# The change-over from convolution to attention, in two halves

### Which function is being tuned?

```python
# x: (8, 750, 80)
y = relu(einsum('blk,ok->blo', five_frames_of(x), W) + b)      # (8, 746, 128)
h = (y - mean(y, (0, 1))) * rsqrt(var(y, (0, 1)) + 1e-5) * gamma + beta
z = layernorm(h)                                                # over the 128 channels
h = h + softmax(z @ z.T) @ z                                    # each sequence by itself
n = layernorm(h)
out = h + haar_ffn(n)            # Haar bands, 64 -> 512 (gelu) -> 64 on the low band
```

### Which lines change?

The `bn_stats` of the first seven sequences (14 of 16) are aggregated as soon as they are there; mean and variance go into two further slots as the statistics of half the frames each, and the final aggregation reads these and the last two. In the change-over every block of `h_ch` is scaled, transposed and measured under its own semaphore count, in banks of PSUM chosen so that TensorE and VectorE use different ones; the odd half's moments, power, normalisation, transposes and copies come first. The fold product goes to another bank, and its copies on ScalarE behind those of h; the scaling of the second sequence's channels moves behind the copies of z. The filler products in the second place go from 20 to 14.

```diff
-WARM_NORM, WARM_Z = 6, 20
+WARM_NORM, WARM_Z = 6, 14
...
+        def h0_ps(i):
+            bank = bank03[:, i - NB, :] if i >= NB else bank03[:, NB, :] if i == 0 else bank67[:, i - 1, :]
+            return bank[:, 0:C]
...
 # GpSimd
-            pool.wait_ge(ln0_step, 4)
-            pool.tensor_tensor(ln_rstd[:, NT:], ln_var[:, NT:], minus_half[:, :], ALU.pow).then_inc(rstd0_ok, 1)
+            for par in (1, 0):
+                lo, hi = NT + NB * par, NT + NB * par + NB
+                pool.wait_ge(ln0_step, 5 if par == 1 else 11)
+                pool.tensor_tensor(ln_rstd[:, lo:hi], ln_var[:, lo:hi], minus_half[:, 0:NB], ALU.pow)\
+                    .then_inc(rstd0_ok, 1)
...
 # TensorE
+            pe.wait_ge(y_ok, 2 * B - 1)
             nc.tensor.matmul(fold_ps, interp2, fc1_t[:, :], start=True, stop=True).then_inc(fold_mm, 1)
...
+                pe.wait_ge(fc2_ok, 1)
+                for i, (ready, count) in ((3, (h_ch_odd_ok, 1)), (0, (h_ch_ok, 1)), (4, (h_ch_odd_ok, 2)),
+                                          (5, (h_ch_odd_ok, 3)), (1, (h_ch_ok, 2)), (2, (h_ch_ok, 3))):
+                    pe.wait_ge(ready, count)
+                    at = tile_cols(i)
+                    nc.tensor.transpose(h0_ps(i), h_ch[:, at:at + P], ident).then_inc(h0_tr, 1)
                 keep_warm(WARM_Z)
...
+                pe.wait_ge(h_ok, 1)
+                for j in range(NB):
+                    pe.wait_ge(z0_dve, j + 1)
+                    last = transpose_z0(NB + j)
+                last.then_inc(z0_odd_tr, 1)
+                pe.wait_ge(z0_act, 1)
+                transpose_z0(2)
+                for j in range(2):
+                    pe.wait_ge(z0_dve, NB + j + 1)
+                    last = transpose_z0(j)
+                last.then_inc(z_tr, 1)
...
 # ScalarE
+                for j in range(NB):
+                    cols = slice(P * j, min(P * j + P, NP))
+                    nc.scalar.activation(h_ch[:, cols], y[:, cols], ACT.Identity,
+                                         bias=bn_shift[:, :], scale=bn_scale[:, :]).then_inc(h_ch_ok, 1)
+                act.wait_ge(st0_ok, NB)
+                nc.scalar.activation(h[0][:, NB:NT, :], bank03[:, 0:NB, 0:C], ACT.Copy).then_inc(h_odd_ok, 1)
+                act.wait_ge(st0_ok, NT)
+                nc.scalar.activation(h[0][:, 0, :], h0_ps(0), ACT.Copy)
+                nc.scalar.activation(h[0][:, 1:NB, :], bank67[:, :, 0:C], ACT.Copy).then_inc(h_ok, 1)
                 act.wait_ge(fold_mm, 1)
                 nc.scalar.activation(fc1_hi[:, :], fold_ps, ACT.Copy, scale=2.0)
                 nc.scalar.activation(fc1_raw, fold_ps, ACT.Copy, scale=2.0).then_inc(folded_ok, 1)
...
+                act.wait_ge(off0_ok, 1)
+                nc.scalar.activation(z[0][:, 2, 0:C], h[0][:, 2, :], ACT.Identity,
+                                     bias=ln_off[:, 2:3], scale=ln_rstd[:, NT + 2:NT + 3]).then_inc(z0_act, 1)
+                act.wait_ge(z0_odd_tr, 1)
+                nc.scalar.activation(zt_hi[:, NPE:2 * NPE], zt0_ps[:, 1, :], ACT.Copy).then_inc(zt0_odd_ok, 1)
                 act.wait_ge(z_tr, 1)
+                nc.scalar.activation(zt_hi[:, 0:NPE], zt0_ps[:, 0, :], ACT.Copy).then_inc(zt_hi_ok, 1)
+                normalise_channels(1)
...
 # VectorE
+            dve.wait_ge(y_st, 2 * B - 2)
+            nc.vector.bn_aggr(bn_part[:, :], bn[:, 0:2 * B - 2, :].rearrange("p a s -> p (a s)")).then_inc(bn_early, 1)
...
-            nc.vector.bn_aggr(bn_mv[:, :], bn[:, :, :].rearrange("p a s -> p (a s)")).then_inc(bn_step, 1)
+            nc.vector.bn_aggr(bn_mv[:, :], bn[:, 2 * B - 2:, :].rearrange("p a s -> p (a s)")).then_inc(bn_step, 1)
...
+                stats(3, 1)
+                stats(4, 3)
+                stats(5, 4)
+                stats(0, 4)
+                moments(1, 0, NB)
+                stats(1, 5)
+                moments(1, 1, 2)
+                stats(2, 6)
+                moments(1, 2, 4)
+                moments(0, 0, NT)
+                moments(0, 1, 8)
+                moments(0, 2, 10)
+                dve.wait_ge(ln0_step, 12)
                 dve.wait_ge(rstd0_ok, 1)
+                dve.wait_ge(h_odd_ok, 1)
+                for j in range(NB):
+                    normalise(NB + j)
+                dve.wait_ge(rstd0_ok, 2)
+                nc.vector.scalar_tensor_tensor(ln_off[:, 2:3], ln_mean[:, NT + 2:NT + 3], -1.0, ln_rstd[:, NT + 2:NT + 3],
                                                ALU.mult, ALU.mult).then_inc(off0_ok, 1)
                 dve.wait_ge(h_ok, 1)
+                for j in range(2):
+                    normalise(j)
+                dve.wait_ge(zt0_odd_ok, 1)
+                nc.vector.tensor_tensor(zt_lo[:, NPE:2 * NPE], zt0_ps[:, 1, :], zt_hi[:, NPE:2 * NPE], ALU.subtract)\
+                  .then_inc(zt0_lo_ok, 1)
                 dve.wait_ge(zt_hi_ok, 1)
+                nc.vector.tensor_tensor(zt_lo[:, 0:NPE], zt0_ps[:, 0, :], zt_hi[:, 0:NPE], ALU.subtract)\
                   .then_inc(zt_lo_ok, 1)
```

More of the change, by code:

```diff
@@ L92, in tower_kernel @@
         y = sb("y", [C, (B - 1) * T + TPAD])
-        bn = sb("bn", [C, 2 * B, 6])
+        bn = sb("bn", [C, 2 * B + 1, 6])
+        bn_part = sb("bn_part", [C, 2])
         bn_mv = sb("bn_mv", [C, 2])
@@ L137, in tower_kernel @@
         wt_ps = bank03[:, 0:2, :].rearrange("p a (g c) -> p a g c", c=C)
-        fc1t_ps, fold_ps = bank03[:, 2, :], bank03[:, 3, :]
+        fc1t_ps, fold_ps = bank03[:, 2, :], bank45[:, 0, :]
         fc2t_ps = bank03[:, 0, 0:KC * CH]
@@ L145, in tower_kernel @@
         zt_ps = bank67[:, :, 0:NPE]
-        h0_ps = bank67[:, :, 0:NB * C].rearrange("p a (j c) -> p a j c", c=C)
+        def h0_ps(i):
+            bank = bank03[:, i - NB, :] if i >= NB else bank03[:, NB, :] if i == 0 else bank67[:, i - 1, :]
+            return bank[:, 0:C]
         zt0_ps = bank03[:, 2:4, 0:NPE]
@@ L184, in tower_kernel @@
         h_tr = sem("h_tr")
+        fc2_ok = sem("fc2_ok")
         h_ok = sem("h_ok")
[L187 to L191, removed]
+        h_ch_odd_ok, h0_tr = sem("h_ch_odd_ok"), sem("h0_tr")
+        st0_ok, ln0_step = sem("st0_ok"), sem("ln0_step")
+        rstd0_ok, h_odd_ok = sem("rstd0_ok"), sem("h_odd_ok")
+        z0_dve, z0_act = sem("z0_dve"), sem("z0_act")
+        off0_ok = sem("off0_ok")
+        z0_odd_tr, zt0_lo_ok = sem("z0_odd_tr"), sem("zt0_lo_ok")
+        zt0_odd_ok = sem("zt0_odd_ok")
+        bn_early = sem("bn_early")
         st2_ok = sem("st2_ok")
@@ L407, in start_attention @@
                 pe.wait_ge(x_lo_ok, B)
[L408 to L416, removed]
-                keep_warm(WARM_Z)
@@ new lines, in start_attention, with transpose_z0 @@
+                for i, (ready, count) in ((3, (h_ch_odd_ok, 1)), (0, (h_ch_ok, 1)), (4, (h_ch_odd_ok, 2)),
[3 more added lines that the diff above has]
+                    nc.tensor.transpose(h0_ps(i), h_ch[:, at:at + P], ident).then_inc(h0_tr, 1)
+                keep_warm(WARM_Z)
+                def transpose_z0(i):
+                    par, j = i // NB, i % NB
+                    rows = min(P, NPE - P * j)
+                    return nc.tensor.transpose(zt0_ps[:, par, P * j:P * j + rows], z[0][0:rows, i, 0:C],
+                                               ident[0:rows, 0:rows])
@@ L430, in transpose_h @@
+                pe.wait_ge(h_ok, 1)
[9 more added lines that the diff above has]
+                last.then_inc(z_tr, 1)
             def transpose_h(b):
-                pe.wait_ge(h_ch_ok, b + 1)
+                pe.wait_ge(h_ch_ok, b + NB)
@@ L442, in transpose_z @@
                 pe.wait_ge(h_ok, b + 1)
-                pe.wait_ge(z_ok, b + 1)
+                pe.wait_ge(z_ok, b)
                 for i in range(NT):
@@ L466, in scores @@
                 if ahead:
+                    pe.wait_ge(zt0_odd_ok, 1)
                     for par in range(2):
@@ L484, in attend @@
                     if isinstance(b, int) and b == 0:
-                        pe.wait_ge(y_ok, 2 * B)
+                        pe.wait_ge(folded_ok, 1)
                     else:
@@ L655, in _ @@
             nc.scalar.activation(fc1_t[:, :], fc1t_ps, ACT.Copy).then_inc(fct_ok, 1)
-            nc.scalar.activation(fc2_t[:, :, :], fc2t_ps.rearrange("p (k c) -> p k c", c=CH), ACT.Copy, scale=0.5)
+            nc.scalar.activation(fc2_t[:, :, :], fc2t_ps.rearrange("p (k c) -> p k c", c=CH), ACT.Copy, scale=0.5).then_inc(fc2_ok, 1)
             def normalise_channels(b):
-                act.wait_ge(h_tr, b)
+                if isinstance(b, int) and b == 1:
+                    act.wait_ge(h0_tr, NT)
+                else:
+                    act.wait_ge(h_tr, b - 1)
                 nc.scalar.activation(h_ch[:, :], y[:, bass.ds(b * T, TPAD)], ACT.Identity,
@@ L663, in copy_h @@
             def copy_h(b, u):
-                act.wait_ge(st2_ok, 2 * b)
+                act.wait_ge(st2_ok, 2 * b - 1)
                 if not (isinstance(b, int) and b < 2):
@@ L726, in start_attention @@
```

(77 more changed lines are left out.)

### What did one profiled run look like?

How to read it: one execution, slowest core, us unless ns; L and a number is a source line. 1 busy time by engine, 2 the same in 40 slices (tenths; PEclk the granted TensorE clock), 3 DMA queues, 4 the chain that set the end, 5 groups by cost and what they waited for, 6 DMA issues and landing times.

```text
span 212.8 us, 4276 instructions
## 1 busy us (share of the span) xinstructions
PE 204.0 (96%) x1429; PEld 166.0 (78%) x1429; DVE 136.9 (64%) x486; ACT 121.9 (57%) x208; POOL 4.5 (2%) x27
## 2 busy tenths in 40 slices
PE   7999999989899999999999999999999999999981
PEld 3899999964469869869879779779779689856650
DVE  1454334435363777868868868868868826499893
ACT  2553344336574278477487486496494598279430
POOL 2000000012200000000000000000000000000000
PEclk9999999999999999999999999999999999999999
DMA  5553420000000000000000000000000000004345
GB/s 142 133 115 79 114 63 0 0 0 0 3 3 0 0 3 0 2 3 0 0 0 0 0 0 0 0 0 0 0 0 0 3 2 0 0 0 150 131 136 163
DMA packets 14868, 6.62 MB, mean 31 GB/s; under 512 B 7912, under 2 KB 14792, under 8 KB 14856
## 3 DMA queue, kind: packets, MB, share of 16 engines
q1 hardware_dynamic: 14166, 5.82, 10.6%
q10 hardware_dynamic: 690, 0.65, 0.9%
HBM read 3.42 MB, written 3.06 MB: 30 GB/s over the span
## 4 chain that ended last, share of the span: by engine, by line
PE 91%; DVE 5%; issue 2%; POOL 1%; ACT 1%; DVEq 0%; ACTq 0%
PE bank L492 31%; PE bank L362 16%; PE bank L475 8%; PE bank L476 7%; PE bank L477 7%; PE bank L524 4%; PE bank L511 2%; PE bank L315 2%; PE bank L512 2%; PE bank L438 2%; PE bank L447 2%; PE bank L332 1%; PE bank L455 1%; PE bank L337 1%; PE bank L572 1%
## 5 line engine op out<-in xcount | busy, mean ns | idle before, releaser
L492 PE MATMUL bank<-z,e 128*128 128x129 f32 (+1 forms) x576 | 69.3, 276 | 0.0
L492 PEld LDWEIGHTS bank<-z,e 128*128 128x128 f32 (+1 forms) x576 | 67.3, 190 | 0.9
L675 ACT ACTIVATE e<-bank,shift_c 128x746 f32<-128x746 f32 x48 | 42.3, 883 | 25.5 <-PE bank L477 24.0
L476 PE MATMUL bank<-zt_lo,zt_hi 128*128 128x373 f16 x96 | 30.8, 321 | 0.2 <-DVE zt_lo L1003 0.2
L477 PE MATMUL bank<-zt_hi,zt_lo 128*128 128x373 f16 x96 | 30.8, 321 | 0.0
L475 PE MATMUL bank<-zt_hi 128*128 128x373 f16 x94 | 30.4, 323 | 0.2
L721 ACT ACTIVATE g<-bank,fc_bias 128x374 f32<-128x374 f32 x32 | 15.7, 573 | 11.0 <-PE bank L512 11.0
L636 ACT ACTIVATE y<-bank,bias_c 128x373 f32 (+1 forms) x16 | 9.1, 572 | 20.0 <-PE bank L362 20.0
L801 DVE BATCH_NORM_STATS2 bn<-y (+1 forms) x16 | 8.8, 548 | 18.0 <-ACT y L636 18.0
L689 ACT ACTIVATE n<-h,ln_off,ln_rstd 128x128 f32<-128x128 f32 x48 | 19.3, 487 | 0.0
L936 DVE TENSOR_SCALAR z<-h,ln_mean,ln_rstd 128x128 f32<-128x128 f32 x42 | 11.4, 343 | 10.3 <-ACT h L667 10.3
(11 more groups left out here) (139 smaller groups left out, 290.5 us busy)
## 6 DMA issues: line engine op xcount, KB each, us to landing
out<-r SPq DMA_DIRECT2D x7, 256.0 KB
xin<-in_x SPq DMA_DIRECT2D x8, 160.0 KB
out<-r SPq DMA_DIRECT2D x7, 117.0 KB
xin<-in_x SPq DMA_DIRECT2D x8, 74.4 KB
xin<-in_x SPq DMA_DIRECT2D x16, 32.0 KB
fc_rows<-in_L_ffn_fc_w SPq DMA_DIRECT2D x1, 256.0 KB, 3.0
out<-r ACTq DMA_DIRECT2D x1, 256.0 KB
xin<-in_x SPq DMA_DIRECT2D x8, 29.2 KB
```

The costliest lines, as they stand in the source:

```text
L476: nc.tensor.matmul(dst, zt_hi[:, at:at + P], zt_lo[:, cols], start=False, stop=False)
L492: last = nc.tensor.matmul(o_ps[:, par, j * (C + 1):(j + 1) * (C + 1)], e[0:rows, k, tile_cols(i):tile_cols(i) + P], z[zu][0:rows, k, :], s ...
L675: nc.scalar.activation(e[:, i, 0:T].rearrange("p (a n) -> p a n", a=2), s_ps[:, i % 2, :, 0:NP], ACT.Exp, bias=shift_c[:, :]).then_inc(e_o ...
```

### How long did it take before?

| | |
|---|---|
| time, median of 3 runs | 215.24 us (214.82 to 215.44) |
| time of the profiled execution | 214.61 us |
| its span | 212.8 us |
| TensorE busy | 204.0 us, 96% |
| VectorE busy | 136.9 us, 64% |
| ScalarE busy | 121.9 us, 57% |
| GpSimd busy | 4.5 us, 2% |
| chain that ended last | TensorE 91%, VectorE 5%, GpSimd 1%, ScalarE 1% |
| granted TensorE clock | 1.00, mean of the span |
| stretch 49.70 to 54.30 us | TensorE busy 4.58 of 4.60 us, clock 1.00 |
| stretch 54.30 to 56.60 us | TensorE busy 1.35 of 2.30 us, clock 1.00 |

### What was expected?

The prediction took TensorE to bound the kernel (91% of the span). Almost nothing from the earlier scale, then the halves, should bring first scores 0.95 us earlier, reaching the end nearly whole: 214.3 us, between 213.7 and 215.0.

### Did it help?

The edit saved 0.68% of the run time.

The kernel after takes 213.65 us (median of 6 runs, 213.06 to 213.94) against 215.13 us (median of 6, 214.54 to 215.44): ratio 0.9932, 95% interval 0.9918 to 0.9947, so 1.1 to 1.8 us faster.

The account below looks back on a forecast made before the run.

Parts of the forecast that it names:

- The sum: Change-over up to the first scores: they start near 55.0 instead of 55.97 us, a gain of 0.95 us.
- an earlier scale: Before the transposes of h: aggregating most statistics early gains only 0 to 0.05 us, as TensorE's six fillers end at 49.09.
- what first scores gain reaches the end: From the first scores on: all later work hangs on them, so their gain reaches the end nearly whole.
- The scaling of the second sequence's channels: ScalarE, after the z copies: the next image's channels, 1.0 us, fit before the first exponentials.
- the halves: Layer norm in change-over: three-column powers take 0.87 us each; odd blocks (1.04 us) end by 53.3, even ones follow.
- The way to the other side: First scores: 14 fillers let the clock fall to 1.2 GHz, about 3 us more, near 217.3 us; slower had chance 0.08.

### Why was the prediction right on the direction and wrong on the size?

**Main cause.** The kernel is 1.48 us faster by the medians because the odd half of z is normalised while GpSimd still takes the even half's power. With the power put back into one instruction for both halves, and nothing else undone, the odd z blocks and with them the first scores start 1.24 us later (+10.13 instead of +8.89 us, counted from the start of the last channel statistics; +10.24 before), and with 20 fillers, which hold the clock, that kernel takes 214.68 us, 0.9985 of before (0.9932 with the whole change). The gain at the first scores is 1.35 us; all but 0.11 us goes when this one overlap goes. It needs the shorter row of fillers as well: with 20 instead of 14, TensorE is still at them when the odd z is there, the first scores start at +9.59 and the kernel takes 214.28 us, 0.9974 of before.

**The step that failed.** The sum gave 0.95 us for the way to the first scores, and it was 1.35 us. Two of its terms were too small, and they are taken up below: an earlier scale was given 0 to 0.05 us because TensorE was thought busy, and it moved the transposes of h by 0.20 us; the odd half was given too long, above all the 1.04 us for its three blocks of z, which took 0.86 us.

**Right: what first scores gain reaches the end.** The time from the first scores with the low part to the end of the span was 156.16 us before (212.8 − 56.64) and 156.15 us after (212.1 − 55.95), and 156.14 to 156.2 us in every profiled variant whose clock held. The scaling of the second sequence's channels, which the forecast put ahead of the first exponentials, fits there: in the profile after it ends at 56.22, and they start at 56.80.

**Wrong: "an earlier scale finds TensorE still busy, 0 to 0.05 us".** The row of six fillers, 47.63 for 1.46 us, was read as TensorE being taken until 49.09. The last of these 1.46 us is the modelled end of a pipelined product: in the kernel after the transposes start 1.29 us after the first filler (48.38 to 49.67), 0.215 us for each of the six. The Trainium skill, "TensorE: Matmul & The Clock Gate", section "Back-to-back issue gap", gives about 216 ns as the isolated gap of a product of 512 columns at the high clock, and about 131 ns in a sustained stream; this row agrees with the first and not with the second. By this pitch TensorE was free at 48.92 before, and what the transposes at 49.12 had to wait for was ScalarE's scaling of the even half, 48.27 to 48.98. So there were 0.2 us to be had: with the aggregation apart as the only change, the first transpose starts 0.20 us and the first scores 0.25 us earlier, and the kernel takes 214.58 us, 0.9982 of before. But this isn't the aggregation's gain in the full change. Without it the kernel after takes 213.23 us, 0.9938 of before, with transposes at +3.20 and first scores at +8.89 like the kernel after itself: there the scaling goes block by block, the first scaled block is ready early enough either way, and the fillers set the start.

**Mis-sized: the halves.** The order forecast (first power, odd z, second power hidden, even z) is the one that ran, and the two powers took 0.85 and 0.87 us, against an estimate of 0.87. The instants were put too late. The odd moments (the odd half's mean and variance) were forecast near +5.57 and the power started at +5.24: 0.20 us of it from the transposes, the other 0.13 us lies between the transposes and the power, in statistics and moments that the forecast didn't list one by one. Odd z was given the 1.04 us that three blocks had taken before; it took 0.86 us and ended at +7.06 instead of +7.57. The even copy was forecast to end at +9.27 and ended at +8.84. In all the first scores came at +8.89, forecast +9.27: 1.35 us for 0.95. The low part gained another 0.09 us, because VectorE has subtracted the odd half (54.60 to 55.15) before the even copy ends at 55.32; before, it was still at the first subtraction when the last copy was ready.

**The way to the other side was real, but not for this order.** Feared was that with 14 fillers the clock would fall in the first scores and cost 3 us. In the kernel after the clock was 1.00 there, and no run showed a loss: z comes earlier by about what the fillers lose, so that from the end of the last filler to the first scores with the low part there are 2.43 us with TensorE busy for 1.44, against 2.36 and 1.35 before. With the same 14 fillers and z as late as before it did happen: with the power in one piece that stretch is 3.67 us with TensorE busy for 1.78, and behind it the clock was 0.50 of full speed until 60.5 us, which cost 1.6 us, not 3; 216.01 us in the median, 1.0047 of before. The kernel before with 14 fillers takes 216.10 us, 1.0046 of that with 20, and its first scores start no earlier; its profiled execution has a stretch of 3.64 us with 1.35 us of work and kept its clock all the same. The Trainium skill, "TensorE: Matmul & The Clock Gate", section "What's actually happening", knows two levels, 1.2 and 2.4 GHz; the rows 0.50 and 1.00 are these two.

**The range.** It went down to 213.7 us and the median was 213.65; three of the six runs lie inside. That the median falls just outside is in part chance; that the gain is larger than forecast isn't. The spread of the runs is mostly ahead of the change: the last channel statistics started between 45.69 and 46.52 us in the eight profiled executions.

**Open.** Why the clock fell in some executions of a variant and not in others isn't known. How much later z could come in the kernel after before its 14 fillers are too few, and what the halves bring without the block-by-block scaling and transposing ahead of them, was not tried: the runs show that all the rest without the halves brings 0.12 us, not that the halves can do without the rest.

### What carries over to other kernels?

Where a slow step on a third engine stands between two stages, cut its operand so that the first half's followers run under the second half's step; here that was worth 1.24 us at the first scores, and shortening the aggregation ahead of it 0.25 us alone and nothing beside it. Filler products belong to the schedule that they fill: when the data comes earlier, shorten them, or they become the wait; shorten them alone, and the clock may fall. Two shortcuts to the same barrier don't add up: look for what holds next (here the row of six fillers) before crediting both.

### What did the runs show of the hardware that was not expected?

The last duration in a row of pipelined products isn't time for which the next one waits: six fillers of 512 columns are recorded with 1.46 us, and the next work started after 1.29 us.

With 14 fillers and late z the mean clock differed between executions of the same kernel: with one power the runs range from 214.39 us at a mean clock of 0.999 to 216.70 us at 0.990. Three blocks of z took VectorE 1.04 us in the kernel before and in its variant with 14 fillers, and 0.86 us in the one with the aggregation apart, with the same instructions; nothing here says why.
